# Products of a tile that nobody reads, put into idle time of TensorE at the two ends of a Mamba-2 block with a LoRA feed-forward layer

### Which function is being tuned?

```
h    = x * rsqrt(mean(x*x) + eps) * norm_w
proj = h @ in_proj_w.T                      # 8192 gate, 8192 hidden, 1024 B, 1024 C, 128 dt
hBC  = silu(causal_conv(proj[hBC], 4 taps))
dt   = softplus(proj[dt] + dt_bias)         # 128 heads
y    = ssm_scan(hid * dt, -exp(A_log) * dt, B, C) + Dp * hid     # chunks of 128 tokens
yg   = y * silu(gate);  yg *= rsqrt(mean of squares in each of 8 groups)
a    = x + (yg * gnorm_w) @ out_proj_w.T
x1   = layernorm(x + a)
f    = x1 @ kernel + bias + (LoRA products, one set for each batch row and one shared)
out  = layernorm(x1 + f)
```

### Which lines change?

VectorE fills 128x512 elements of `ygh`, a tile that is first written much later, with zeros as its first instruction. TensorE gets a helper that issues n float32r matmuls of 128x512 from `ygh` into a bank whose content nobody reads. It runs 14 times as soon as the zeros are there, twice after each of the four chunks' transposes, and twice more before `project(0)`. At the end it runs 11 times after the last output projection and twice after the transposes of the layer norm's result; there `ygh` holds values of the last group. The signal that the transposes are done keeps its place behind the last of them.

```diff
+            def keep_clock(n, o):
+                for _ in range(n):
+                    nc.tensor.matmul(o[:, :], ygh[:, 0, :], ygh[:, 0:KD, :].rearrange("p k n -> p (k n)"),
+                                     start=True, stop=True)
+
+            pe.wait_ge(s_idle, 1)
+            keep_clock(14, bank[7])
             pe.wait_ge(s_id, 16)
             for c in range(NC):
                 pe.wait_ge(s_xn, c + 1)
                 for k in range(KD):
                     ins = nc.tensor.transpose(bank[k][:, c * P:(c + 1) * P],
                                               xn[:, c, k * P:(k + 1) * P], id_sb[:, :])
-            ins.then_inc(s_xT, 1)
+                if c == NC - 1:
+                    ins.then_inc(s_xT, 1)
+                keep_clock(2, bank[7])
+            keep_clock(2, bank[7])
             project(0)
...
             project_out(LAST, 3)
+            keep_clock(11, bank[3])
             pe.wait_ge(s_weffs, KD)
             pe.wait_ge(s_x1, 1)
             for k in range(KD):
                 ins = nc.tensor.transpose(bank[4][:, k * P:(k + 1) * P], acc[:, k * P:(k + 1) * P],
                                           id_sb[:, :])
             ins.then_inc(s_x1T, 1)
+            keep_clock(2, bank[3])
             pe.wait_ge(s_x1c, 1)
...
+            V.memset(ygh[:, 0:KD, :].bitcast(F32), 0.0).then_inc(s_idle, 1)
             for c in range(NC):
                 dve.wait_ge(s_rx, c + 1)
                 V.tensor_scalar(xn[:, c, :], px[:, c, :], rx[:, c:c + 1], None, ALU.mult
```

### Where does the old version spend its time?

One profiled execution on the slowest core, in us unless ns is written; L12 is line 12 of the kernel. 1 busy time (PEld: TensorE's weight loads), 2 busy tenths in 40 slices (PEclk: granted clock), 3 DMA queues, 4 the chain that ended last, 5 costly groups with the idle time before them and its releaser, 6 DMA issues.

```text
span 473.4 us, 6550 instructions; the slowest of 8 cores (467.6 to 473.4 us)
## 1 busy us (share of the span) xinstructions
PE 444.4 (94%) x2150; PEld 346.2 (73%) x2150; DVE 346.5 (73%) x501; ACT 303.2 (64%) x497; POOL 365.0 (77%) x256
## 2 busy tenths in 40 slices
PE   3897999999999999999999999999999999899955
PEld 2746777777778878787878878887878777677642
DVE  1595699668974898569966898579866996876652
ACT  4547567657964786568855796478665885766410
POOL 6418457976997799987997799779998799767740
PEclk9999999999999999999999999999999999989996
DMA  8915924263446435264436345445436434222110
GB/s 228 312 48 184 302 96 134 89 224 132 154 136 196 180 135 141 92 233 136 134 111 223 134 134 155 181 159 169 117 98 223 146 115 151 111 89 90 50 61 22
DMA packets 24592, 68.96 MB, mean 146 GB/s; under 512 B 3216, under 2 KB 3744, under 8 KB 23152
## 3 DMA queue, kind: packets, MB, share of 16 engines
q1 hardware_dynamic: 24144, 67.95, 43.7%
q10 hardware_dynamic: 288, 0.52, 0.4%
q0 software_dynamic: 128, 0.09, 0.2%
HBM read 68.22 MB, written 0.33 MB: 145 GB/s over the span
## 4 chain that ended last, share of the span: by engine, by line
POOL 48%; PE 22%; issue 18%; DVE 7%; DMA 2%; ACT 2%; POOLq 0%; SPq 0%; DVEq 0%; ACTq 0%
POOL wcl L1053 15%; POOL wgl L1060 11%; POOL wol L1065 11%; PE bank L330 5%; PE bank L332 5%; PE bank L331 5%; POOL ysv L1082 3%; POOL ysv L1088 3%; POOL ysv L1094 2%; DMA rawc<-w_tiles 2%; PE bank L410 2%; DVE conv L794 2%; POOL hc L1076 2%; DVE sg L936 1%; PE bank L382 1%
## 5 line engine op out<-in xcount | busy, mean ns | idle before, releaser
L794 DVE SCALAR_TENSOR_TENSOR conv<-bank,ctab,conv 128x511 f32<-128x511 f32 (+3 forms) x240 | 169.9, 708 | 56.1 <-ACT conv L619 50.5
L1053 POOL TENSOR_TENSOR wcl<-rawc,wch 128x512 fp32r<-128x512 f32 x81 | 113.5, 1401 | 36.1 <-ACT wch L589 26.8
L330 PE MATMUL bank<-hTh,wch 128*128 128x512 f32 (+1 forms) x324 | 131.5, 406 | 5.2 <-DVE hTl L923 2.2
L332 PE MATMUL bank<-hTh,wcl 128*128 128x512 f32 (+1 forms) x324 | 124.2, 383 | 0.0
L331 PE MATMUL bank<-hTl,wch 128*128 128x512 f32 (+1 forms) x324 | 123.8, 382 | 0.0
L619 ACT ACTIVATE conv<-bank,ctab 128x512 f32<-128x512 f32 x80 | 59.6, 746 | 67.7 <-PE bank L332 67.6
L1060 POOL TENSOR_TENSOR wgl<-rawg,wgh 128x1024 fp32r<-128x1024 f32 x32 | 76.9, 2405 | 21.8 <-ACT wgh L596 19.6
L1065 POOL TENSOR_TENSOR wol<-rawo,woh 128x1024 fp32r<-128x1024 f32 x30 | 75.9, 2530 | 13.0 <-ACT woh L605 11.9
L330 PEld LDWEIGHTS bank<-hTh,wch 128*128 128x128 f32 x324 | 61.8, 191 | 23.4 <-POOL wcl L1053 9.7
L332 PEld LDWEIGHTS bank<-hTh,wcl 128*128 128x128 f32 x324 | 61.8, 191 | 12.7
L331 PEld LDWEIGHTS bank<-hTl,wch 128*128 128x128 f32 x324 | 62.0, 191 | 12.0 <-issue 1.7
(11 more groups left out here) (133 smaller groups left out, 663.2 us busy)
## 6 DMA issues: line engine op xcount, KB each, us to landing
rawc<-w_tiles SPq DMA_DIRECT2D x81, 256.0 KB, 3.5
rawg<-w_gate SPq DMA_DIRECT2D x32, 512.0 KB, 5.3
rawo<-w_out SPq DMA_DIRECT2D x32, 512.0 KB, 3.8
dec<-cs_scr SPq DMA_DIRECT2D x8, 1024.0 KB, 7.9
dec<-lora_a SPq DMA_DIRECT2D x1, 1024.0 KB, 10.2
ysv<-lora_b SPq DMA_DIRECT2D x1, 1024.0 KB, 12.8
weff<-ffn_w SPq DMA_DIRECT2D x1, 1024.0 KB, 9.3
sg<-x ACTq DMA_DIRECT2D x2, 256.0 KB, 4.7
```

Source lines behind the costliest of these rows:

```text
L330: nc.tensor.matmul(out_, wh, xh, start=first, stop=False)
L332: return nc.tensor.matmul(out_, wl, xh, start=False, stop=last)
L794: V.scalar_tensor_tensor(out=o, in0=i, scalar=tab(g, w + TAPS - 1 - s), in1=o, op0=ALU.mult, op1=ALU.add).then_inc(done, 1)
L1053: G.tensor_tensor(wcl[:, m % NW].rearrange("p k n -> p (k n)"), rawc[:, m % NRAW, :], wch[:, m % NW].rearrange("p k n -> p (k n)").bitcast ...
```

### How long did it take before?

| | |
|---|---|
| time, median of 2 runs | 475.18 us (474.49 to 475.86) |
| profiled execution, its own time | 475.3 us |
| its slowest core, span of the instructions | 473.4 us (core 1) |
| spans of the 8 cores | 467.6 to 473.4 us |
| PE busy | 444.4 us (94%) |
| POOL / DVE / ACT busy | 365.0 / 346.5 / 303.2 us |

### What happened to the run time?

Run time went down by 0.88%.

| | before | after |
|---|---|---|
| median of all runs | 476.39 us (13 runs) | 472.38 us (14 runs) |
| ratio, 95% interval | | 0.9912 [0.9884, 0.9939] |
| profiled execution, its own time | 475.3 us | 472.73 us |
| spans of the 8 cores in it | 467.6 to 473.4 us | 467.4 to 470.8 us |

A forecast was written before the change was run, and what follows sets the result against it. It took TensorE's lower rate in the first projections and feed-forward product to delay the end: 2.5 + 2.3 - 0.3 = 4.5 us off 475.2 gives 470.7, about half a microsecond perhaps lost, so 471.0 us, range 468.5 to 475.0.

The forecast's parts named there:

- Both places lie on the path, and the higher rate goes through to the end: First projections and final feed-forward product both lie on the path that sets the end and wait for TensorE's lower rate.
- The half microsecond set aside for a loss in between: Pipeline after the start: about half a microsecond of the start's gain may be lost again, so 471.0 us, not 470.7.
- The terms for core 1: Core 1's gain: 2.5 + 2.3 - 0.3 = 4.5 us, taking 475.2 to 470.7 us.
- 2.5 us at the start: First projections on core 1: about 13 products at 0.19 us too much each, 12 of them `project(0)`.
- 2.3 us at the end: Feed-forward product on core 1: 6.04 us at the low rate against core 3's 3.70 us; 2.3 us to gain.
- 0.3 us of overhang: Last transposes: the 11 products take 2.5 us, which is the gap; 0.3 us counted for what they overhang.
- The step from core 1 to the metric: Core 1's 4.5 us taken as the kernel's gain; cores with one fall only gain less but are shorter already.
- 14 products at 0.43 us end near 7.3 us, when the transposes begin: Start of core 1: added products take 6.0 us from about 1.3 us on, filling the idle time before the transposes.
- The strongest way to the other side: Chunks turned at low rate: pairs cost 0.86 us, transposes end 3 us later, nothing won at the end; about 478 us.
- One reading: Feed-forward product of core 1, eight records taking 6.04 us: the profile grants 0.50 of the clock there.

### Why was the prediction right, and which of its steps were not?

All means here are over all cores and the counted runs of a kernel; "slowest" is the mean over the runs of the slowest core's span. The "products at the start" are the 14 added ahead of the transposes of x, a pair behind each of its four chunks and two more ahead of the first projection; the "products at the end" are the 11 and the 2 around the last transposes. The feed-forward product is the last multiplication of the kernel.

| kernel | runs | mean span, us | slowest, us | difference |
|---|---|---|---|---|
| before | 30 | 471.35 | 474.97 | 3.62 |
| products at the start alone | 11 | 470.35 | 474.31 | 3.96 |
| products at the end alone | 10 | 469.58 | 473.44 | 3.86 |
| full change without the pairs at the start | 9 | 469.76 | 473.42 | 3.66 |
| full change, 3 products at the end for 13 | 8 | 468.61 | 471.42 | 2.81 |
| full change without the 14 products | 9 | 470.33 | 471.51 | 1.18 |
| full change | 15 | 468.46 | 470.65 | 2.19 |

The runs were made in three sessions. The kernel before was measured again beside the one without the 14 products: mean span 471.15 us, slowest 474.97 us, over 11 runs. The full change comes from a session of its own, with a measured ratio of 0.9912 to the kernel before, so differences between it and the others are known less well than those within a session; the two means of the kernel before differ by 0.2 us.

**The main cause.** TensorE ran at its lower rate (a product of 512 columns every 0.43 us instead of 0.23 us) in one or both of two stretches of the critical path, on seven of the eight cores in the trace before, and the added products keep it at the higher rate there. In the trace before, three of eight cores had the low rate in the first projections and six in the feed-forward product, which took 3.70 to 6.75 us; in the trace after, none in either, and 3.70 us everywhere. Left in alone, the products at the end bring the mean span down by 1.77 us (471.35 to 469.58 us), and those at the start by 1.00 us; together 2.89 us. From run to run the standard error of the first two differences is near 0.2 us. The traces account for it. The feed-forward product took 5.40 us as the mean of eight cores, 1.70 us over 3.70 us; and of the first 24 projections of each core, 35 in all started 0.20 us late each, which is 0.9 us for a core on average.

**Time and direction: right.** 471.0 us was forecast with 468.5 to 475.0 us as the range, from 475.18 us; 472.38 us was measured. The ratio 0.9912 makes 471.0 us of the 475.18 us that the forecast started from.

**Both places lie on the path, and the higher rate goes through to the end: right.** On core 1 the 13th projection, with which `project(0)`, the first tile, is over, started at 18.42 us before and at 16.95 us after, and the start of the last output product moved from 456.90 to 455.27 us: 1.47 us at the start became 1.63 us at the end. Over all eight cores the mean time between these two starts was 438.5 us before and 438.6 us after. The half microsecond set aside for a loss in between was not lost. And each end alone moved the mean span, as above.

**The terms for core 1: the sum right, the terms mis-sized.** 2.5 us at the start, 2.3 us at the end and 0.3 us of overhang were put down. It got 1.6 us from the start: without the low rate 2.4 us were won between the first and the 13th projection, but its x came later this time (its first chunk was taken up by ScalarE at 6.66 us against 4.17 us, and the first projection started at 14.10 us against 13.17 us). The end gave 2.34 us in the product and another 0.45 us that the sum had not: the four last transposes also ran at the low rate, and from their start to that of the product it was 1.76 us before and 1.31 us after. The overhang was nil: from the last output product to the transposes 2.86 us before and after. 1.6 + 2.3 + 0.5 = 4.4 us, and the span fell by 4.5 us (473.4 to 468.9 us). That the sum fits so well is luck: when x comes differs from one execution to the next, and the transposes at the low rate and the overhang that was nil made up for it.

**The step from core 1 to the metric: wrong.** The forecast took what core 1 loses as the gain, saying that cores with the low rate in one place only gain less but are shorter already. Which cores fall to the low rate, and where, is drawn anew in each execution (in 30 runs of the kernel before, each of the eight cores was the slowest at least twice), and the metric is the worst of eight draws. The mean span fell by 2.9 us only; the other 1.4 us of the 4.3 us by which the slowest fell is the distance from the mean to the slowest, 3.62 us before and 2.19 us after. With the products at one end alone that distance stays at 3.9 us, so that the metric gains 0.7 us and 1.5 us, not half of 4.3 us each, and neither ratio (0.9977 and 0.9975) is clear of 1. The kernel without the 14 products says the same from the other side: its mean span is 1.9 us worse than with them, yet its slowest core only 0.9 us, since all its cores are late alike (distance 1.18 us). The recorded spans bear this out. Eight spans drawn at random from all those of one kernel have a largest of 474.7 us on average for the kernel before (475.0 us measured), 473.9 us with the start alone (474.3 us), 473.3 us with the end alone (473.4 us) and 470.7 us with the full change (470.7 us). No run fixed the draw. That the forecast for the metric comes out at the measured time is therefore luck in part: the loss of one core in one execution was about as large as a mean gain and a smaller spread together.

**"14 products at 0.43 us end near 7.3 us, when the transposes begin": wrong.** They began at 1.47 us and took 4.81 to 5.90 us, as the rate rises in the midst of them, and the first transposes, which wait for x and the identity tile, began as late as 9.18 us. Of the idle time that this leaves, 2.47 us were followed by the low rate on core 5, while 2.75 us on core 1 and 2.13 us on core 2 did no harm.

**The strongest way to the other side was real, on one core of eight.** The forecast named it for all cores: low rate while the chunks are turned, each pair 0.86 us, the first projection late. In the profile after it happened on core 5: pairs of 1.00 and 0.76 us from start to start of what follows (0.54 us at the high rate), first projection at 15.64 us, and that core set the end at 470.8 us. Taking the 14 products away makes it happen on all eight (first projections at 14.44 to 16.48 us) and costs 1.9 us of the mean span. The forecast's price for it, about 478 us with nothing won at the end, was too high: even then the ratio to the kernel before was 0.9921 and the median 473.30 us, as the feed-forward product still took 3.70 us on all cores. The 14 and the pairs need each other: without the pairs six cores fall again, and the mean span is 469.76 us, as if nothing had been done at the start. Of the end's 13 products, 3 are enough for nearly all: 3.70 us on seven of eight cores, mean span 0.15 us above the full change and slowest core 0.8 us above it, which the runs cannot tell from nothing.

**One reading was too simple.** The forecast says that the profile grants 0.50 of the clock in the feed-forward product of core 1. That holds from its start at 461.52 us up to 466 us; from 461.5 to 467.5 us the granted clock is 0.60, so the rate rose again within the product, and it took 6.04 us, less than twice the 3.70 us of the high rate.

### What carries over to other kernels?

Read the distance between the starts of equal matmuls in the idle-rich stretches, on every core, not on the slowest alone: 0.43 us against 0.23 us for 512 columns is a loss that no busy share shows. Where the metric is the slowest of many cores, close every place at which a core can draw a loss; closing one of two brought 0.7 to 1.5 us here, closing both 4.3 us. A filler that itself stands on the path, as the pairs do, must run at the high rate, so lead it with fillers that cost nothing. Letting those last until the data can have come is the next thing to try; no run here did it.

### What did the runs show that was not expected?

The profile does not seem to record the low rate ahead of a core's first change of level. These rows give the busy time of each engine in two stretches of core 1 before (after the window its length, then PE's busy time and number of matmuls; the number behind POOL is PEclk, the granted clock):

```profile
core 1: us, PE busy (x) PEld busy (x) DVE busy (x) ACT busy (x) POOL busy (x), PEclk, DMA share, GB/s
13.00:18.00 5.00, 4.83 (x12) 3.85 (x13) 2.00 (x4) 1.59 (x3) 2.61 (x5) 1.00 0.88 284
18.00:22.00 4.00, 4.00 (x19) 3.35 (x18) 1.88 (x3) 2.63 (x5) 0.82 (x1) 1.00 1.02 323
```

Both claim 1.00, while 12 matmuls were recorded in the first 5 us and 19 in the next 4 us; and in the profile of the end alone, cores with 11 to 13 low starts show a mean clock of 0.999. So in these stretches go by the distance of the starts. The Trainium skill, "TensorE: Matmul & The Clock Gate", section "Seeing it yourself", warns that single clock events in the trace are not fully to be trusted; this trace agrees. The same page, section "Wait — 56ns, not 53.3ns?", gives 426.7 ns from start to start at 512 columns for the lower level; the 0.43 us here agree. It gives 215.7 ns for the higher level, while the float32r products of this kernel show 0.23 us, and it is this measured distance that counts here.

Equal idle time does not lead to equal rates: with 1.79 us of idle time ahead of the last transposes, one core of eight had the low rate in the feed-forward product and seven did not; with the 2.47 us of before, six had it and two did not.

A third such place is left, which the change does not touch. Core 4 after the change, in the last group:

```profile
412.55 0.77 PE L331 MATMUL bank<-woh,ygh 128*128 128x512 f32 x1 [2.67 <-issue]
413.11 0.63 PE L332 MATMUL bank<-wol,ygh 128*128 128x512 f32 x1
413.54 0.63 PE L333 MATMUL bank<-woh,ygl 128*128 128x512 f32 x1
```

TensorE idled 2.67 us there and came back at 0.43 us a product. Seven of the eight cores show a granted clock under 0.9 over the 15 us from 405 us on. In the profile before it was five, in that of the end alone one, so a part of what differs between single profiles may come from here. In the 15 runs of the full change, the 22 core spans with a mean granted clock of at least 0.998 averaged 467.1 us and the other 98 averaged 468.8 us. Cores at a high clock throughout may differ in other ways too, so the difference of 1.7 us is only a hint at what closing this place would bring; it was not tried.
